# A diagonal state-space scan whose last difference moves into TensorE's accumulation

### What does this kernel compute?

```python
# x: 2 sequences of 1024 tokens, 128 wide; 256 channels, 16 complex states each
xz = jnp.einsum('bld,ed->bel', hidden_states, in_proj_w)
x, z = jnp.split(xz, 2, axis=1)
x = silu(depthwise_causal_conv4(x, conv_w) + conv_b)
dtA = exp(log_dt)[:, None] * (A_re + 1j * A_im)
dB = (jnp.exp(dtA) - 1.0) / A
K = 2.0 * jnp.real(jnp.einsum('hn,hnl->hl', C * dB, jnp.exp(dtA[:, :, None] * ell)))
y = causal_convolution(x, K) + D_skip * x      # the reference takes an FFT
out = jnp.einsum('bel,de->bld', y * silu(z), out_proj_w)
```

### What does the change do?

VectorE's subtraction at the end of a group is dropped. Its two products, the real part times the cosine and the imaginary part times the sine, are written to two tiles, `hc[k % 2][0]` and `hc[k % 2][1]`, and `to_outputs` multiplies `F1` by both of them into the same bank. The sign is taken care of ahead of the second scan, where the operands of a subtraction are swapped. The second `hc` tile takes 1024 more words of each partition for the two buffers.

```diff
-        hc = [place(at + 512 * n, GC, B, NJ) for n in range(2)]; at += 1024
+        hc = [[place(at + 1024 * n + 512 * a, GC, B, NJ) for a in range(2)] for n in range(2)]; at += 2048
...
-                    for g in range(4):
-                        r = slice(32 * g, 32 * g + 32)
-                        o = bank[4 + k % 2][r, 64 * c:64 * c + 64].rearrange("p (b j) -> p b j", b=B)[:, :, 1:NJ]
-                        ins = pe.matmul(o, F1[r, mc, 1:Q + 1], hc[k % 2][r, c, :, 0:NJ - 1], start=False, stop=True)
+                    for a in range(2):
+                        for g in range(4):
+                            r = slice(32 * g, 32 * g + 32)
+                            o = bank[4 + k % 2][r, 64 * c:64 * c + 64].rearrange("p (b j) -> p b j", b=B)[:, :, 1:NJ]
+                            ins = pe.matmul(o, F1[r, mc, 1:Q + 1], hc[k % 2][a][r, c, :, 0:NJ - 1], start=False, stop=(a == 1))
...
-                link(dve, dve.tensor_tensor(pc, pc, pd, SUB))
+                link(dve, dve.tensor_tensor(pc, pd, pc, SUB))
                 dve.wait_ge(rho_ready, k + 1)
                 dve.tensor_tensor_scan(pb_, rho_g[k % 2], pa, 0.0, MUL, ADD)
                 link(dve, dve.tensor_tensor_scan(pd, rho_g[k % 2], pc, 0.0, MUL, ADD))
-                dve.tensor_tensor(pa4, pb4, cj, MUL)
-                link(dve, dve.tensor_tensor(pc4, pd4, sj, MUL))
                 if k >= 2:
                     dve.wait_ge(y_ready, k - 1)
-                dve.tensor_tensor(hc[k % 2], pa4, pc4, SUB).then_inc(state_ready, 1)
+                dve.tensor_tensor(hc[k % 2][0], pb4, cj, MUL)
+                dve.tensor_tensor(hc[k % 2][1], pd4, sj, MUL).then_inc(state_ready, 1)
```

### Where does the old version spend its time?

How to read it: one execution, slowest core, us unless ns; L and a number is a source line. 1 busy time by engine, 2 the same in 40 slices (tenths; PEclk the granted TensorE clock), 3 DMA queues, 4 the chain that set the end, 5 groups by cost and what they waited for, 6 DMA issues and landing times.

```text
span 828.9 us, 12074 instructions
## 1 busy us (share of the span) xinstructions
PE 616.4 (74%) x4620; PEld 349.2 (42%) x4620; DVE 528.5 (64%) x971; ACT 412.1 (50%) x570; POOL 166.0 (20%) x148
## 2 busy tenths in 40 slices
PE   4936587667699999766899989935869947139891
PEld 2413576445588778313222222201423315127770
DVE  8999899779788768659452365135933565203775
ACT  2650000046377777654899989933446615103330
POOL 6622000056410000302000000002110000552654
PEclk9985798776899999888799999976979967559996
DMA  4001500200000000604620000000263100161530
GB/s 171 0 0 16 143 4 4 115 0 2 0 1 2 0 1 2 248 1 127 202 78 1 5 28 19 2 26 0 77 200 130 52 26 0 54 200 48 180 112 32
DMA packets 32085, 47.87 MB, mean 58 GB/s; under 512 B 13271, under 2 KB 18201, under 8 KB 31225
## 3 DMA queue, kind: packets, MB, share of 16 engines
q1 hardware_dynamic: 28397, 36.21, 13.5%
q0 software_dynamic: 3632, 10.90, 3.9%
HBM read 34.56 MB, written 10.34 MB: 54 GB/s over the span
## 4 chain that ended last, share of the span: by engine, by line
PE 44%; DVE 30%; issue 8%; ACT 7%; DMA 4%; SPq 3%; POOL 3%; POOLq 0%; ACTq 0%; DVEq 0%
PE banks L1275 6%; PE banks L1256 6%; ACT work L1308 4%; PE banks L223 4%; PE banks L224 4%; PE banks L225 4%; PE banks L1438 4%; PE banks L1448 3%; DVE work L295 3%; PE banks L1252 2%; DVE work L294 2%; PE banks L785 2%; POOL x_sorted L1527 2%; SPq L1057 1%; PE banks L265 1%
## 5 line engine op out<-in xcount | busy, mean ns | idle before, releaser
L1308 ACT ACTIVATE work<-banks 128x1024 f32<-128x1024 f32 (+2 forms) x192 | 173.4, 952 | 35.8 <-PE banks L1256 34.2
L1256 PE MATMUL banks<-half 32*128 32x512 f32 (+2 forms) x384 | 89.2, 487 | 14.6 <-POOL half L1001 6.7
L1275 PE MATMUL banks<-work,arena 128*32 128x512 f32 (+2 forms) x768 | 96.7, 576 | 2.9 <-DVE work L1345 2.3
L1256 PEld LDWEIGHTS banks<-half 32*128 32x128 f32 x384 | 35.5, 185 | 110.6 <-ACT work L1308 83.0
L1345 DVE TENSOR_TENSOR work<-work,cst 128x1024 f32<-128x1024 f32 x32 | 38.0, 1222 | 65.5 <-ACT work L1308 65.5
L862 ACT ACTIVATE arena<-banks,w_m_b 128x512 f32<-128x512 f32 x80 | 55.2, 691 | 42.6 <-PE banks L225 42.6
L223 PE MATMUL banks<-half 128*128 128x512 f32 x160 | 67.0, 419 | 3.5 <-ACT half L866 2.0
L224 PE MATMUL banks<-half 128*128 128x512 f32 x160 | 64.8, 405 | 0.0
L225 PE MATMUL banks<-half 128*128 128x512 f32 x160 | 64.6, 404 | 0.0
L923 DVE TENSOR_TENSOR arena<-arena,banks 128x512 f32<-128x512 f32 x64 | 44.0, 687 | 25.2 <-ACT arena L862 24.0
L846 DVE TENSOR_TENSOR half<-arena,half 128x512 fp32r<-128x512 f32 x74 | 52.9, 720 | 3.6 <-ACT half L872 2.2
(11 more groups left out here) (276 smaller groups left out, 1267.4 us busy)
## 6 DMA issues: line engine op xcount, KB each, us to landing
half<-q_parts SPq DMA_DIRECT2D x32, 256.0 KB, 3.8
q_parts<-half SPq DMA_DIRECT2D x16, 256.0 KB, 4.2
arena<-arena SPq DMA_DIRECT2D x64, 64.0 KB, 2.1
arena<-in_rope SPq DMA_DIRECT2D x2, 1536.0 KB, 8.5
half<-k_parts SPq DMA_DIRECT2D x16, 128.0 KB, 3.4
x_sorted<-in_empty SPq DMA_DIRECT2D x1, 1950.0 KB, 14.3
arena<-x_sorted SPq DMA_DIRECT2D x15, 130.0 KB, 4.0
w_m_w<-in_m_w SPq DMA_DIRECT2D x1, 1280.0 KB
```

What stands on the lines that cost most here:

```text
L1256: ins = pe.matmul(bank[kv][:, 0:4 * w].rearrange("p (h q) -> p h q", h=4), k_rows[n][r, b, k0:k0 + 128], q_rows[r, b, :, q0:q0 + w], start ...
L1275: ins = pe.matmul(bank[4 + o % 2][32 * kv:32 * kv + 32, 0:4 * w], vt[n][:, tile, kv, :], p[:, kv % 2 * CH:kv % 2 * CH + 4 * w], start=(kt ...
L1308: act.activation(p, two[hp][:, :, 0:4 * w], ACT.Exp, scale=HD ** -0.5).then_inc(exp_done, 1)
```

### How long did it take before?

| | before |
|---|---|
| median of 3 runs | 830.89 us (830.35 to 834.04) |
| profiled execution | 830.72 us, span 828.9 us |
| TensorE busy | 616.4 us (74%) |
| VectorE busy | 528.5 us (64%) |
| the chain that ended last | PE 44%, DVE 30%, issue 8%, ACT 7% |

### What was expected?

The prediction took TensorE, with its added matmuls, to pace the middle groups instead of VectorE. Middle groups -0.6, last three groups -2.1, start +1.7 and end +1.8 us sum to +0.8 us: 831.7 us, range 828.3 to 835.3 us.

### Faster or slower?

About level: a run takes 0.47% more time than it did.

The changed kernel takes 836.92 us (median of 20 runs, 833.05 to 843.44), the kernel before 833.17 us over its 20 runs on the same chips. The ratio is 1.0047, with a 95% interval of 1.0026 to 1.0068. The medians differ by 3.75 us. The profiled execution has a span of 834.0 us, 5.1 us more than the one before; what follows compares these two executions.

A forecast was written before the change was run, and what follows sets the result against it.

The forecast's parts named there:

- VectorE sheds 0.7 us a group: Middle of the scan: dropping the difference and the pause ahead of it takes VectorE's group from 8.28 to some 7.55 us.
- TensorE becomes the pacemaker in the middle: Middle groups: TensorE's work of 8.6 or 7.7 us a group exceeds VectorE's 7.55 us, so TensorE sets the pace.
- the size of TensorE's group: Middle groups: outputs half as long again, 4.9 or 4.0 us, make 8.6 or 7.7 us; three groups at -0.2 us each.
- the two ends: Scan's start and end, TensorE alone on the path: longer outputs cost +1.7 us near the start, +1.8 us in group 7.
- the groups with other work on VectorE: Last three groups, with other VectorE work or no states left to make: the 0.7 us comes through whole, -2.1 us.
- The adverse case: Scan: TensorE's clock stays lower or its longer instruction stream stalls; middle groups 9 us or more, 836 us; chance 0.16.
- the faster case: Scan: TensorE at full clock throughout, five groups win 0.6 us each, 828.5 us; faster by over 0.5% given 0.08.

### Why was the prediction wrong?

**The main cause.** The kernel is 0.47% slower because TensorE's instructions do not arrive fast enough for the added matmuls. They came in blocks of 256 (128 matmuls with their weight loads), one in about 3.7 us. A scan group grew from two blocks to two and a half, so from 7.4 to 9.3 us at that pace, and the middle groups, 8.28 us before, took 9.10, 8.74 and 9.61 us. Three runs bear it out. With the second product's matmuls cut from 62 columns to 2, and as many instructions, the kernel stayed at 1.0044 of the time before, so the columns are not the cause. With both products in one matmul of 128 columns TensorE was busy for nearly as long over the three middle groups (22.06 us, and 22.76 us in the changed kernel), but with fewer instructions they took 22.76 us instead of 27.45 us, and the kernel fell to 0.9966. And with the bulk weight loads moved from the start of the scan to its middle, the stop at the start shrank from 3.19 to 0.45 us and one of 3.31 us appeared beside the loads, 2.3 us behind a piece of instructions that came late: the long stops are waits for instructions. That the short ones are too is read from their place in the trace.

The Trainium skill, "Runtime: NRT & Kernel Launch", section "Instruction fetch mechanics", says that instructions are refilled in 16 KiB blocks of 256. The trace agrees: 128 matmuls between stops, 0.67 MB in 41 pieces. The same section says that the cost of crossing a block boundary is "mostly hidden". Here it was not: the crossings that showed cost 0.3 to 1.3 us each with next to no other traffic, and 3.2 us at the end of the bulk loads. The measurement decides.

**Right: VectorE sheds 0.7 us a group.** It was 0.73 us: with VectorE's part alone, and no added matmul, groups fell from 8.28 to 7.55 us and the kernel to 0.9951.

**Right: TensorE becomes the pacemaker in the middle.** Its waits for VectorE over the scan went from 16.7 to 4.0 us.

**Wrong: the size of TensorE's group, and here the forecast failed.** It scaled the outputs by one and a half from the pace of the matmuls, to 7.7 us a group at full clock and 8.6 us at a lower one, and so let three middle groups win 0.6 us in all. They lost 2.6 us. The matmuls themselves were sized about rightly: TensorE was busy for 7.4 to 7.9 us in each of the three groups, and in the one that took 9.61 us, 2.1 us were two stops of 0.82 and 1.29 us, which leaves 7.5 us. What was left out of the sum is the delivery of the instructions. It hardly showed in the middle groups before, where TensorE stood 1.1 to 1.9 us for VectorE in each and blocks could arrive meanwhile (a reading of the trace, not tested); but stops of 2.4 us and 0.9 us without a releaser stood early in the scan in the trace of before and were not followed up.

**Nearly right: the two ends.** The start was put at +1.7 us and measured +2.54 us; 0.74 us of that is the longer stop for instructions around the bulk loads (2.45 to 3.19 us in the chain that ended last), the rest 1.8 us of matmuls. The last group was put at +1.1 us (1.8 less 0.7) and measured +0.51 us: the last outputs, 3.58 us before and 4.88 us now, took half a microsecond less than one and a half times the old ones, with a granted clock of 0.52 in their first 3.35 us and 1.00 in the 1.53 us after, where it had been 0.50 throughout.

**Right: the groups with other work on VectorE.** Groups 5 and 6 gave back 1.44 us, twice 0.72 us, as forecast; TensorE had the transpose and the gate as slack.

**The adverse case named the cause.** The forecast put a clock that stays low, or stalls of the longer instruction stream, at 836 us and gave a slower kernel a chance of 0.16. The stalls it was, the clock it was not: the middle group that took longest in the changed kernel, 9.61 us, ran at a granted clock of 1.00. That 836 us is so near is luck. Three groups of 9 us with the forecast's other terms make 834.5 us, and what the end would add was not sized; nor does the faster case come out at its 828.5 us, since five groups at -0.6 us, the last at -0.7 us and the two ends make 830.7 us.

The measured 836.92 us lies 1.6 us above the range, and part of that is the start of the count: the kernel before ran 2.3 us slower over its 20 runs than over the 3 the forecast started from. The measured difference of 3.75 us on the forecast's 830.89 us would be 834.6 us, inside the range, but reached by another way than the forecast's +0.8 us: the middle groups alone were off by 3.2 us.

### What carries over to other kernels?

Before giving TensorE many small matmuls to save an elementwise pass, count instructions as well as columns: a matmul of 32-bit floats stood in this trace as two matmuls and two weight loads, and 256 such instructions took about 3.7 us once TensorE led. Idle time on an engine that waits for another may be hiding the arrival of its program, so it is not all free to be filled. A stop without a releaser that returns after a fixed number of instructions is the sign to look for, and fewer, wider matmuls brought the pace back here, though the run that shows it leaves out the sum of the two products.

### What did the runs show of the hardware that was not expected?

Without other traffic, too, TensorE stood at the end of its blocks of instructions: 128 matmuls that keep it busy for 2.59 us took 3.88 us from stop to stop, in two places of the changed kernel, with the DMA engines 1 to 2% busy. Ordinary loads delay the next block: around loads of 200 to 450 GB/s a stop lasted 2.4 to 3.3 us in four runs with the added matmuls, and 0.45 us in the same place without the loads. With the loads beside it a piece of instructions came 4.7 us after the end of the stop before it, against 1.1 to 1.7 us without. And the middle groups did not get longer in the order of the clock: in the changed kernel they took 9.10, 8.74 and 9.61 us at granted clocks of 0.86, 0.95 and 1.00.
